# Two attention layers: one head instead of four with its probabilities as stationary operand in the last head group

**Profiler page.** The page is one execution under the profiler, slowest core; times in us unless marked ns, Lnnn a source line. Parts: engine busy times, 40 slices in busy tenths (PEclk is TensorE's granted clock), DMA queues, the critical chain, the costliest instruction groups (busy, mean ns, idle before and its releaser), DMA issues.

```text
span 101.0 us, 1896 instructions; the slowest of 8 cores (99.3 to 101.0 us)
## 1 busy us (share of the span) xinstructions
PE 93.4 (92%) x680; PEld 68.4 (68%) x680; DVE 63.2 (63%) x179; ACT 54.7 (54%) x127; POOL 46.0 (46%) x57
## 2 busy tenths in 40 slices
PE   5979998988999999899999989999999999999980
PEld 2346665545778635555756559963899899999970
DVE  0453786789414574599788521155289857988761
ACT  4314545866660132355896953013877689888500
POOL 6910961537999006999999998000007000000000
PEclk9999999999999599999999999556999999999999
DMA  1699999850000410015000000000000000000001
GB/s 52 95 294 289 258 338 231 263 209 24 3 6 0 133 75 3 0 28 183 0 0 6 0 0 0 0 6 0 0 0 0 0 0 0 10 0 0 0 0 52
DMA packets 3481, 6.46 MB, mean 64 GB/s; under 512 B 640, under 2 KB 2064, under 8 KB 3472
## 3 DMA queue, kind: packets, MB, share of 16 engines
q1 hardware_dynamic: 3184, 6.24, 21.6%
q10 hardware_dynamic: 288, 0.10, 0.4%
HBM read 6.21 MB, written 0.13 MB: 63 GB/s over the span
## 4 chain that ended last, share of the span: by engine, by line
PE 62%; DVE 15%; ACT 7%; DMA 6%; issue 4%; POOL 2%; SPq 1%; DVEq 0%; ACTq 0%; POOLq 0%
PE bank L1013 7%; PE bank L1160 7%; PE bank L835 6%; PE bank L1118 6%; DMA w_qk<-in_w_qk 6%; PE bank L865 5%; PE bank L929 4%; PE bank L995 4%; PE bank L943 3%; PE bank L868 3%; ACT probs L446 2%; PE bank L927 2%; PE bank L1087 2%; PE bank L1137 2%; POOL probs L352 2%
## 5 line engine op out<-in xcount | busy, mean ns | idle before, releaser
L835 PE MATMUL bank<-warm 128*128 128x512 bf16 (+3 forms) x70 | 21.0, 410 | 1.3 <-DVE warm L547 1.1
L446 ACT ACTIVATE probs<-bank 128x384 f32<-128x384 f32 (+1 forms) x30 | 14.8, 542 | 6.8 <-PE bank L940 4.1
L331 POOL TENSOR_TENSOR W_low<-W,W_high 128x1024 fp32r<-128x1024 f32 x7 | 16.5, 2358 | 0.5
L329 POOL TENSOR_TENSOR W_high<-W,one 128x1024 fp32r<-128x1024 f32 x7 | 13.3, 1893 | 4.5 <-DMA W<-in_experts 4.5
L518 ACT ACTIVATE probs<-bank,cols 128x256 f32<-128x256 f32 x32 | 13.4, 466 | 2.2 <-PE bank L1118 1.8
L835 PEld LDWEIGHTS bank<-warm 128*128 128x128 bf16 x70 | 8.3, 123 | 8.6 <-issue 3.9
L760 DVE TENSOR_TENSOR k_stack<-probs,q_stack 128x512 fp32r<-128x512 f32 x14 | 10.0, 720 | 3.4 <-ACT q_stack L525 3.2
L628 DVE TENSOR_REDUCE peak<-bank 128x2 fp32r<-128x512 f32 x16 | 10.4, 686 | 1.7 <-PE bank L929 1.5
L623 DVE TENSOR_REDUCE block_peak<-bank 128x3 f32<-128x384 f32 x16 | 8.1, 551 | 1.3 <-PE bank L927 1.3
L419 ACT ACTIVATE low_part_q<-bank,cols 128x256 fp32r<-128x256 f32 x8 | 4.5, 563 | 7.0 <-PE bank L865 7.0
L1160 PE MATMUL bank<-q_stack,W_high 128*128 128x256 f32 x28 | 8.2, 292 | 0.1
(11 more groups left out here) (165 smaller groups left out, 201.6 us busy)
## 6 DMA issues: line engine op xcount, KB each, us to landing
W<-in_experts SPq DMA_DIRECT2D x7, 512.0 KB, 7.8
w_qk<-in_w_qk SPq DMA_DIRECT2D x1, 512.0 KB, 9.5
W_first<-in_experts SPq DMA_DIRECT2D x1, 512.0 KB, 10.1
w_qk<-in_w_qk SPq DMA_DIRECT2D x1, 384.0 KB, 5.9
wmod<-in_L_wmod SPq DMA_DIRECT2D x1, 256.0 KB, 7.0
rows_bc<-in_rows SPq DMA_DIRECT2D x1, 132.0 KB, 6.1
x_in<-in_x SPq DMA_DIRECT2D x1, 128.0 KB, 2.7
wmod<-in_L_wmod SPq DMA_DIRECT2D x1, 128.0 KB, 2.4
```

The source lines that it names most:

```text
L329: pool.tensor_tensor(W_parts[0][:, e - 1, :], landed, one[:, 0:1].to_broadcast([P, WIDE]), ALU.mult).then_inc(w_high, 1)
L331: pool.tensor_tensor(W_parts[1][:, e - 1, :], landed, W_parts[0][:, e - 1, :], ALU.subtract).then_inc(w_low, 1)
L446: act.activation(p[:, 0:width], ps[:, 0:width], ACT.Exp, scale=SCALE).then_inc(cols_free, 1)
L835: pe.matmul(ps[:, 0:P * m], warm[:, :], warm[:, None, :].to_broadcast([P, m, P]), start=True, stop=True)
```

**Starting point.**

- median of 3 runs: 101.89 us (101.55 to 102.2)
- profiled execution: 102.71 us, with a span of 101.0 us on its slowest core
- spans of the eight cores: 99.3 to 101.0 us
- mean granted TensorE clock of that core: 0.948 of full speed
- busy: PE, DVE, ACT, POOL: 93.4, 63.2, 54.7, 46.0 us
- chain that ended last: PE, DVE, ACT, DMA: 62%, 15%, 7%, 6% of the span
- products of the last head groups (L1013), 56 instructions: 7.5 us busy; 7.0% of the chain
- products of groups 0 to 2 (L995): 3.6% of the chain
- warming products (L835), 70 instructions: 21.0 us busy; 6.3% of the chain

**Reference program.**

```python
# x: (8, 256, 128); one batch element per core
h = layernorm(x) * (1 + ca) + sa
# attention, causal
att = einsum('bhqd,bhkd->bhqk', q, k) / sqrt(8)
att = where(tril(ones((256, 256))), att, -inf)
y = einsum('bhqk,bhkd->bhqd', softmax(att, -1), v)
x = x + ga * (y @ Wo + bo)
f = layernorm(x) * (1 + cb) + sb
# ffn block: a second attention, not causal, then the experts
h = layernorm(f) * ln1_g + ln1_b
o = einsum('bhqk,bkhd->bqhd', softmax(q @ k^T / sqrt(8), -1), v)
xf = f + o @ w_o + b_o
h = layernorm(xf) * ln2_g + ln2_b
gw, topi = softmax(top_2(h @ gate_w + gate_b))
moe = sum over e of ew[e] * (relu(h @ W1[e] + b1[e]) @ W2[e] + b2[e])
return x + gb * (xf + moe)
```

**Modification.** The last group is split. Heads 12 to 14 are multiplied as the other groups are (A3), with the values stationary, and go through a copy (y3), a transpose (T3) and a normalisation of three heads (n3). Head 15 alone keeps its probabilities stationary: L0 makes its first 128 queries and L1 its last 128, and z0 in DVE_ORDER normalises both halves in two pairs of instructions. The transposes of the joined heads wait for n3 and for head 15's half. The copy y2 is made by ScalarE in layer 0 and, with y1, by VectorE in layer 1. Some waits are left out where the orders imply them. All three order tables of both layers and the numbers of warming products are set anew.

```diff
--- before.py
+++ after.py
@@ -30,23 +30,23 @@
 TOPK_W = 8
 
 
-WARM = {"start": 39, "shift": 4, "silu": 2, "hT0": 16, "v": 8, "end0": 1, "wo0": 1, "x1": 15, "stats1": 17,
-        "f": 3, "stats2": 13, "h1": 9, "end1": 2, "wo1": 3, "xf2": 19, "stats3": 1, "h3": 5}
+WARM = {"start": 38, "shift": 3, "silu": 1, "hT0": 6, "v": 2, "end0": 14, "wo0": 11, "x1": 21, "stats1": 20,
+        "f": 5, "stats2": 16, "h1": 1, "end1": 3, "wo1": 5, "xf2": 26, "stats3": 1, "h3": 14}
 
 PE_ORDER = (
-    "P0 V0 R1,R0 P1 W5 R2,R3 P2 W1 R5,R4 W3 S0 R7,R6,C0 C1 P3 C2,C3,R8,R9 S1 M0 R10,C5,R11,C4 A0 C6,R12,R13,C7 "
-    "T0 S2 R15,C8,R14,C9 A1 C11 C10 W2 S3 T1 W6 C12,C13 A2 C14,C15 W4 L12 T2 L13 L14 L15",
-    "W4 P0 W2 V0 W4 R1,R0 P1 W9 R2,R3 P2 R4 R5 W5 S0 R7,R6,C0,C1 W13 R9 C2 C3,R8 S1 P3 R11,C5 R10,C4 A0 C7,C6 "
-    "R13 R12 S2 T0 W4 R15,C8,R14,C9 A1 C10 C11 S3 T1 W3 C12 C13 A2 C14,C15 W3 T2 L13 L14 L12 L15",
+    "P0 W5 V0 R1,R0 P1 W4 R2,R3 P2 W2 R4,R5 S0 W11 R7,C0,R6,C1 P3 C3,R9,R8,C2 S1 M0 R10,R11,C5,C4 A0 "
+    "R12,C7,R13,C6 W6 S2 T0 R14,R15,C8,C9 A1 C10,C11 T1 S3 C13,C12 A2 C14,C15 T2 W5 A3 L0 L1 T3",
+    "P0 V0 W5 W7 R0,R1 P1 W7 R2,R3 P2 R4 R5 S0 W7 R6 C1,C0,R7 W7 W4 C3 R8,C2,R9 S1 P3 C5,R10,R11 C4 A0 C6,C7,R13 "
+    "R12 S2 T0 W3 W1 R15,R14,C8,C9 A1 C10 C11 S3 W5 T1 C13,C12 A2 C14 C15 W3 T2 A3 W3 L0 T3 W3 L1",
 )
 ACT_ORDER = (
-    "q0 k0 q1 k1 v0 q2 k2 s0 e0 e1 q3 k3 e3 e2 s1 m0 e5 e4 y0 e6 e7 s2 e9 e8 y1 e11 e10 s3 e12 e13 e14 e15",
-    "q0 k0 q1 k1 v0 k2 q2 s0 e0 e1 e2 e3 s1 q3 k3 e5 e4 y0 e7 e6 s2 e8 e9 y1 e10 e11 s3 e12 e13 e14 e15",
+    "q0 k0 q1 k1 q2 k2 s0 v0 e0 e1 q3 k3 e3 s1 e2 m0 e4 e5 y0 e7 e6 s2 e8 e9 y1 e10 e11 s3 e12 e13 y2 e14 e15",
+    "q0 k0 q1 k1 v0 q2 k2 s0 e1 e0 e3 e2 s1 q3 k3 e4 e5 y0 e6 e7 s2 e8 e9 e10 e11 s3 e12 e13 e14 e15",
 )
 DVE_ORDER = (
-    "q0 k0 x1 x0 q1 k1 x3 x2 q2 p0 x4 x5 k2 x6 x7 q3 p1 x9 x8 k3 g0 x11 x10 g1 g2 p2 x13 x12 g3 g4 n0 x15 x14 p3 "
-    "n1 y2 n2 n3",
-    "q0 k0 x0 x1 q1 k1 x2 x3 x4 x5 q2 k2 x7 x6 x8 x9 q3 x11 k3 x10 x13 x12 n0 x14 x15 n1 y2 n2 n3",
+    "q0 k0 x1 x0 q1 k1 x2 x3 p0 q2 x5 x4 k2 x7 x6 p1 q3 x9 x8 k3 x10 x11 g0 g1 p2 g2 x12 x13 g3 x15 n0 x14 p3 n1 "
+    "g4 n2 y3 z0 n3",
+    "q0 k0 x0 x1 q1 k1 x2 x3 q2 x4 x5 k2 x6 x7 x8 x9 q3 x11 k3 x10 x13 x12 x15 x14 n0 y1 n1 y2 n2 y3 n3 z0",
 )
 
 
@@ -65,7 +65,21 @@
 
 PE_AT, ACT_AT, DVE_AT = ([places(order) for order in orders] for orders in (PE_ORDER, ACT_ORDER, DVE_ORDER))
 PE_POS, ACT_POS, DVE_POS = ([positions(order) for order in orders] for orders in (PE_ORDER, ACT_ORDER, DVE_ORDER))
-Y_STEPS = GROUPS + 1
+
+
+def y_counts(order):
+
+    counts, n = {}, 0
+    for token in order.split():
+        for step in {"n": (token,), "z": ("z0", "z1")}.get(token[0], ()):
+            n += 1
+            counts[step] = n
+    return counts
+
+
+Y_AT = [y_counts(order) for order in DVE_ORDER]
+Y_STEPS = GROUPS + 2
+LAST = HEADS - 1
 
 
 def heads_of(g):
@@ -431,17 +445,12 @@
 
             def exps(L, n):
                 act.wait_ge(cols_full, L * HEADS + PE_AT[L][f"C{n}"])
-                used_by = L * HEADS + n - RING
-                if used_by >= 0 and leads(ACT_AT[L], "e", n):
-
-                    layer, group = used_by // HEADS, used_by % HEADS // GH
-                    if group < GROUPS - 1:
-                        act.wait_ge(av_full, layer * (GROUPS - 1) + group + 1)
-                    else:
-                        act.wait_ge(last_full, layer * NT + NT)
+                group = (n - RING) // GH
+                if n >= RING and PE_POS[L][f"A{group}"] > PE_POS[L][f"C{n}"]:
+                    act.wait_ge(av_full, L * GROUPS + group + 1)
                 p = probs[:, n % RING, :, :].rearrange("p t q -> p (t q)")
                 ps = col_bank[n % 2]
-                if ACT_AT[L][f"e{n}"] < HEADS:
+                if n < LAST:
                     width = T + P if L == 0 else 2 * T
                     act.activation(p[:, 0:width], ps[:, 0:width], ACT.Exp, scale=SCALE).then_inc(cols_free, 1)
                 elif L == 0:
@@ -455,10 +464,9 @@
                                        ACT.Exp, scale=SCALE).then_inc(done, 1)
 
             def y_out(L, g):
-                done = L * (GROUPS - 1) + g
+                done = L * GROUPS + g
                 act.wait_ge(av_full, done + 1)
-                if done >= 2:
-
+                if g >= 2 and PE_POS[L][f"T{g - 2}"] > PE_POS[L][f"A{g}"]:
                     act.wait_ge(y_full, done - 1)
                 act.activation(y_sb[done % 2][:, :], av_bank[:, 0:T], ACT.Copy).then_inc(y_sb_done, 1)
 
@@ -618,12 +626,10 @@
                 g, c = divmod(n, GH)
                 dve.wait_ge(rows_full, L * HEADS + PE_AT[L][f"R{n}"])
                 if L == 0:
-                    if g >= 2 and leads(DVE_AT[0], "x", n):
-                        dve.wait_ge(peak_done, g - 1)
                     dve.tensor_reduce(block_peak[g % 2][:, c, 1:4], row_bank[n % 2][:, 0:3 * P].rearrange("p (b k) -> p b k", b=3),
                                       AX.X, ALU.max).then_inc(rows_free, 1)
                 else:
-                    if leads(DVE_AT[1], "x", n):
+                    if g >= 2 and PE_POS[L][f"S{g - 2}"] > PE_POS[L][f"R{n}"]:
                         dve.wait_ge(shift_full, L * GROUPS + g - 1)
                     dve.tensor_reduce(peak[g % 2][:, :, c, SHIFT], row_bank[n % 2][:, :].rearrange("p (t k) -> p t k", t=NT),
                                       AX.X, ALU.max).then_inc(rows_free, 1)
@@ -631,41 +637,39 @@
             def join_peaks(g):
 
                 dve.wait_ge(rows_free, last_of(DVE_AT[0], "x", heads_of(g)))
-                if g >= 2:
+                if g < 2:
+                    dve.wait_ge(shift_zeroed, 4)
+                elif PE_POS[0][f"S{g - 2}"] > max(PE_POS[0][f"R{n}"] for n in heads_of(g)):
                     dve.wait_ge(shift_full, g - 1)
-                else:
-                    dve.wait_ge(shift_zeroed, 4)
                 dve.tensor_reduce(peak[g % 2][:, :, :, SHIFT].rearrange("p t c -> p c t"),
                                   block_peak[g % 2][:, :, :].rearrange("p c (t b) -> p c t b", t=NT), AX.X, ALU.max).then_inc(peak_done, 1)
 
-            def last_y_out(L):
-
-                g = GROUPS - 2
-                done = L * (GROUPS - 1) + g
+            def y_out(L, g):
+
+                done = L * GROUPS + g
                 dve.wait_ge(av_full, done + 1)
-                dve.wait_ge(y_full, done - 1)
+                if g >= 2 and PE_POS[L][f"T{g - 2}"] > PE_POS[L][f"A{g}"]:
+                    dve.wait_ge(y_full, done - 1)
                 dve.tensor_copy(y_sb[done % 2][:, :], av_bank[:, 0:T]).then_inc(y_sb_done, 1)
 
             def y_normalize(L, g):
 
-                done = L * Y_STEPS + DVE_AT[L][f"n{g}"]
-                dve.wait_ge(y_full, L * (GROUPS - 1) + g + 1)
-                ps = q_bank[:, 0:T].rearrange("p (t c w) -> p t c w", t=NT, c=GH)
-                dve.reciprocal(y_inv[L][:, g, :, :, :], ps[:, :, :, HD:HD + 1]).then_inc(y_inv_done, 1)
-                dve.wait_ge(y_inv_done, done)
-                dve.tensor_tensor(y_norm[L][:, :, GH * g:GH * g + GH, :], ps[:, :, :, 0:HD],
-                                  y_inv[L][:, g, :, :, :].to_broadcast([P, NT, GH, HD]), ALU.mult).then_inc(y_done, 1)
-
-            def last_normalize(L):
-
-                g = GROUPS - 1
-                for t in range(NT):
-                    dve.wait_ge(last_full, L * NT + t + 1)
-                    ps = row_bank[t][:, 0:P].rearrange("p (c w) -> p c w", c=GH)
-                    dve.reciprocal(y_inv[L][:, g, t, :, :], ps[:, :, HD:HD + 1]).then_inc(y_inv_done, 1)
-                    dve.wait_ge(y_inv_done, L * Y_STEPS + GROUPS + t)
-                    dve.tensor_tensor(y_norm[L][:, t, GH * g:GH * g + GH, :], ps[:, :, 0:HD],
-                                      y_inv[L][:, g, t, :, :].to_broadcast([P, GH, HD]), ALU.mult).then_inc(y_done, 1)
+                heads = GH if g < GROUPS - 1 else GH - 1
+                dve.wait_ge(y_full, L * GROUPS + g + 1)
+                ps = q_bank[:, 0:T].rearrange("p (t c w) -> p t c w", t=NT, c=GH)[:, :, 0:heads, :]
+                inverse = y_inv[L][:, g, :, 0:heads, :]
+                dve.reciprocal(inverse, ps[:, :, :, HD:HD + 1]).then_inc(y_inv_done, 1)
+                dve.wait_ge(y_inv_done, L * Y_STEPS + Y_AT[L][f"n{g}"])
+                dve.tensor_tensor(y_norm[L][:, :, GH * g:GH * g + heads, :], ps[:, :, :, 0:HD],
+                                  inverse.to_broadcast([P, NT, heads, HD]), ALU.mult).then_inc(y_done, 1)
+
+            def last_normalize(L, t):
+
+                dve.wait_ge(last_full, L * NT + t + 1)
+                inverse = y_inv[L][:, GROUPS - 1, t, GH - 1, :]
+                dve.reciprocal(inverse, row_bank[t][:, HD:HD + 1]).then_inc(y_inv_done, 1)
+                dve.wait_ge(y_inv_done, L * Y_STEPS + Y_AT[L][f"z{t}"])
+                dve.tensor_scalar(y_norm[L][:, t, LAST, :], row_bank[t][:, 0:HD], inverse, None, ALU.mult).then_inc(y_done, 1)
 
```

(48 more changed lines are left out.)

**Estimate beforehand.** It took a serial chain ending each attention layer, with TensorE's thin products on it, as the bound where the change acts. Savings of 1.7 + 0.2 + 0.5 = 2.4 us, discounted to 2.1 us, gave 99.8 us, range 98.6 to 101.2 us.

**Effect.** The edit saved 3.2% of the run time.

The new kernel takes 99.0 us (median of 10 runs, 98.61 to 100.41) against 102.33 us before (median of 10). The ratio is 0.9681, with a 95% interval of 0.9648 to 0.9713: 3.2% faster. Ratios here compare only the runs in which neither die's cores were slowed, while medians are of all runs, so a ratio can differ from the quotient of the medians beside it. The profiled execution took 98.73 us, with a span of 97.0 us on its slowest core, core 0; before it took 102.71 us, with a span of 101.0 us.

The account below looks back on a forecast made before the run.

Parts of the forecast that it names:

- the new tail of layer 1 saves 1.7 us: End of layer 1: new tail of 3.3 us replaces an old stretch of 5.0 us, saving about 1.7 us.
- the 4.57 us that the prediction took for the 32 thin instructions: Layer 1 from 60.99 us: time the head-by-head products of nine columns were said to hold the path.
- 3.0 against 2.7 us: End of layer 0: old chain 3.0 us, new about 2.7 us, as masked heads made the old cheaper; counted as 0.2 us.
- about 0.5 us of clock comes back: Slowed-clock slices, about 63 to 71 us and near 33 to 35 us: fewer thin products and more warming recover 0.5 us.
- 1.7 + 0.2 = 1.9 us: Ends of both layers: saving forecast from the shorter chains, 1.7 us in layer 1 plus 0.2 us in layer 0.
- the early and middle reorderings are neutral: Early and middle orders: no net effect, plus or minus 0.4 us, since their waits belong to DVE and ACT hand-overs.
- The other side: Layer ends: clock still falls, longer warming runs at half speed on the path, 103.0 us; chance of over 1% slower 0.08.

**Why the prediction was right, and where its sum was mis-sized.**

The prediction was 99.8 us with a range of 98.6 to 101.2 us, chance 0.77 of over 1% faster; measured were 99.0 us, ratio 0.968 (0.965 to 0.971).

**Main cause.** Before, the last four heads of a layer were multiplied in a run of thin products: nine moving columns and a full load of probabilities as the stationary operand for each. Taking three of the four heads out of it shortened the chain at the end of each layer, and it kept TensorE's clock from falling there (with the form alone on all cores in layer 0 and on five of eight in layer 1, in the new kernel's profile on all in both). With that form alone put into the kernel before, orders and warming as they were, the time fell to a ratio of 0.973 (0.957 to 0.989), and in its profile the stretches from the last exponential of a layer onward were 0.7 us (9.7 to 8.9) and 1.4 us (39.1 to 37.7) shorter, medians of eight cores. The new kernel as a whole has 0.8 and 1.5 us there. With the new orders and warming alone the ratio was 0.994 (0.982 to 1.005).

**The step "the new tail of layer 1 saves 1.7 us" had the right form and the wrong parts.** The new tail was priced at 3.3 us and took 3.18 us. The stretch did shrink by more than was forecast on the slowest core, from 5.06 to 3.18 us. But the 4.57 us that the prediction took for the 32 thin instructions was read on a core where the clock fell inside them. On four other cores of the same profile they took 3.49 us. At full clock the stretch was 3.97 us before (core 0, from 60.35 us to the second transpose at 64.32 us), so the chain itself is 0.8 us shorter; the other 1.1 us of core 2 is clock. A row's duration with the clock down was counted as work that the edit removes. For layer 0 the prediction had the chain right: 3.0 against 2.7 us, and from the last exponential to the second transpose it measured 3.0 and 2.65 us.

**The step "about 0.5 us of clock comes back" was far too small.** On the slowest core it is 1.1 us inside the stretch. Behind it, in layer 1, the time from the last normalisation (ending at 65.99 us before, 62.42 us after) to the second of the additions that take the projection in (67.80 and 63.78 us) is 0.45 us shorter, with the projection at 0.67 us instead of 0.92 us. This is clock and not order: with the new form alone, orders and warming of before, it is the same 1.36 us on the cores whose clock stayed up. In layer 0, from the second transpose to the first projection of layer 1, it was 6.7 us on the slowest core before and 6.3 us with the new form alone, again with the same orders and warming. Together this is about 2.0 us of the 4.0 us between the slowest cores' spans. The prediction's 1.7 us contained 1.1 of them, which is why the sum came out close: that is luck, since form was put at 1.7 + 0.2 = 1.9 us where the chains give 1.1 us, and clock at 0.5 us where it gave 2.0 us.

**Why the clock holds.** Before, TensorE was busy by the profile in every microsecond of the thin stretch, 7 to 12 products each, and the granted clock still fell from 1.00 to 0.50 at about 63 us and stayed there until 70 us. With 4 units of warming (512 columns) between the heads it fell just the same, ratio 1.013. With 12 units between them it stayed at 0.996 to 1.000 on all cores, and each head's eight instructions took 0.79 to 0.81 us instead of up to 1.52 us. So the thin products and their weight loads do not bring the clock down whatever stands between them; the same products with enough warming between them left it up. The new form removes most of the thin stretch at its source. The Trainium skill, TensorE: Matmul & The Clock Gate, section "What's actually happening", says that "the default state is throttled, and activity releases the throttle". The trace with 12 units agrees, with its 1.000. The section "HAM oscillation — how this bites in real kernels" of that page of the Trainium skill names idle gaps of TensorE as what drops the clock. This case shows a fall without such a gap in the profile, at a PE busy share of 1.00, so here the busy share did not tell that the clock would fall. What it is about the thin products that lets it fall, no run here shows.

**The step "the early and middle reorderings are neutral" was wrong by a small amount.** The heads' sections got 0.4 us shorter each (22.1 to 21.7, 21.7 to 21.3), and the new orders and warming by themselves give the same. Their total effect was hidden when they stood alone, since the clock still fell behind layer 1 on all cores and behind layer 0 on two; there, on the slowest core, 25 units of warming held the path for 2.6 us at half clock. With the form in, the new orders show: on one and the same chip the form with the old orders had a ratio of 0.973 (0.957 to 0.989), with the new orders and the old table of counts 0.955 (0.949 to 0.960); the intervals touch, so the size of this is loose. The first section, up to the first projection, is 0.4 us shorter in the new kernel and 0.0 us shorter with the same tables in the old form, so it is not credited to the change.

**The other side, "the clock still falls and the longer warming is then on the path", did not come, but its mechanism is real.** It is just what the slowest core showed with the new tables in the old form. In the new form the condition is missing. The danger was in the other direction: with all late warming taken out of the new kernel the clock fell to a mean of 0.91 to 0.93 and the ratio was 1.025 (1.008 to 1.042), so the form pays only together with warming of some amount. It need not be the new amount, as the 0.955 with the old table of counts shows.

**What adds up.** By sections, medians of eight cores: 0.8 us at the end of layer 0 and 1.5 us at the end of layer 1 from the form, 0.8 us from the orders within the heads, 0.4 us at the start not explained, 3.4 us in all before rounding; the ratio gives 0.032 x 102.33 = 3.3 us. How the 2.2 us of the form divide between chain and clock differs by core. From the last exponential of a layer, where the section starts, to the second transpose the chain at full clock is 0.6 us shorter in layer 1 (3.77 to 3.14 us) and 0.3 us in layer 0 (2.99 to 2.65 us), core 0 before and after. That leaves some 1.3 us for the clock on the median core, and more on the slowest. The kernel before with 12 units between the thin heads gives the same by another way: its clock stayed up, and it gave back 0.8 us in layer 1 and 0.5 us in layer 0 of what the added products cost.

**What to carry to other kernels.**

Before a duration goes into a sum, look at the granted clock of its stretch and at the same row on the other cores: 3.49 us here and 4.72 us there is one piece of work at two clocks, and only the first number is work that an edit removes. Price the clock as a term of its own, with what follows it (projections, the next dense products), for taking late warming out turned a gain of 3.2% into a loss of 2.5%. Where small products with a full stationary load stand in a row, turning them so that the wide operand moves can both shorten the chain and hold the clock, as here with 0.9 and 1.3 us.

**What the runs showed of the hardware.**

- A stretch with TensorE busy at 1.00 by the profile let the granted clock fall to 0.50 here, where its products moved nine columns. With 4 units of warming between the heads it still fell, and with 12 it stayed at 0.996 to 1.000 on all cores.
- The fall comes at different places in the same code on the eight cores of one execution: inside the thin stretch of layer 1 on four cores, behind it on the other four. That alone made 3.49 us into 4.12 to 4.72 us, and one of the four was the slowest core, which sets the time.
- What stands behind a fall pays too. Without late warming, eight products ahead of the experts took 3.75 us, against 1.99 us at full clock in the kernel before, and the heads of layer 1 took 23.0 us instead of 21.3 us.
